# Two sequences' gates side by side on ScalarE, the small gate table first in SyncE's queue, ternary absolute values on ScalarE

## The chip, the cores and the metric

The program runs on the 8 cores of one Trainium2 chip. Every core runs the same code on two of the sixteen sequences of a batch; weights and tables are read whole by each. The metric is the device time of the slowest core in microseconds, the median of several executions. TensorE (PE), VectorE (DVE), ScalarE (ACT), GpSimd (POOL) and SyncE (SP) each run their own instructions strictly in the order in which they are written; semaphores are the only thing that ties them together.

## The reference, cut to what matters

Four blocks, each with a residual: a gated linear recurrence, a feed-forward layer whose weights are looked up from 16 values, an attention over features, and a feed-forward layer with ternary weights. `x` is 16 x 256 x 256.

```python
x = x + recurrence(layernorm(x))
x = x + ffn_lut(layernorm(x))
x = x + feature_attention(layernorm(x))
x = x + ffn_ternary(layernorm(x))

# recurrence
gate_x = sigmoid(block_diagonal(x, ig_w) + ig_b)
gate_a = sigmoid(block_diagonal(x, ag_w) + ag_b)
log_a = -8.0 * gate_a * softplus(a_param)
a = exp(log_a)
multiplier = where(t == 0, 1.0, sqrt(1.0 - exp(2.0 * log_a)))
h[t] = a[t] * h[t-1] + x[t] * gate_x[t] * multiplier[t]
# ffn_lut: w = lut[idx] for gate, up, down;  down(silu(gate(x)) * up(x))
# ffn_ternary: groups of 64 weights: q = clip(round(w / mean|w|), -1, 1) * mean|w|
#   h = silu(gate(x)) * up(x);  proj(rms_norm(h))
```

## The kernel before, in words

Each core holds its 512 tokens as four tiles of 128 (two per sequence; `b` is the sequence, 0 or 1). The program is one list of small steps for each engine, written out as calls: `masks(l, e)`, `lookup(l, e)` and so on. A step waits on its semaphores and then issues one or a few instructions; what stands behind it on that engine waits too.

- **Looked-up weights.** 9 lookups `l`, each of 4 steps `e`. DMA brings the index tile `idx[l % 4]` (`load_idx`, SP). For every `e`, VectorE makes a mask (`masks`, L809: index equal to entry), TensorE multiplies it with the spread table (`lookup`, L1237, 12 small matmuls, into bank 4 or 5), ScalarE rounds the bank to `fw_hi` or `fd_hi` (`lookup_high`, L461), VectorE subtracts for `fw_lo` or `fd_lo` (`lookup_low`, L814). Six mask buffers and two banks are the ring: a mask waits for TensorE to be through with the one six before it, and `lookup(l, 0)` waits for `lookup_low(l - 2)`. The table itself is made on VectorE from 16 values that come with the gates' weights in `gate_s` (`gate_bias`, `table_parts`, `table_spread`, L719 to L734).
- **Gates.** Per sequence: layer norm (`ln_stats`, `ln_mean`, `ln_var` on VectorE, `ln_pow` and `ln_shift` on GpSimd, `ln_norm_even` on VectorE and `ln_norm_odd` on ScalarE), transposes (`ln_turn`), `ln_copy`, two gate products (`gate`), four `gate_tanh` (L466), `decay` and `decay_square` (exp, L472 and L478), `clamp_square` (L818), the square root `multiplier` (L484), `first_step` (L828, writes 0.5 into column 0), `normalized_x` (L833), two scans (`recurrence`, L838), `turn_back` (L1255) and `add_to_x(1, b)` (L773).
- **First feed-forward.** `f_up(m, b)`, 12 matmuls for each of 6 tiles `m` (6 for the last), `f_silu`, `f_mult`, `f_high`, `f_low`, `f_down(m, b)`. `f_up(m, b)` with `m` of 2 and up waits for `f_mult(m - 2, b)`.
- **Attention.** `qk_product`, `scores`, `s_max`, `s_bias`, `s_exp`, `s_recip`, `p_norm`, `weighted`, `values`, `attended`.
- **Ternary feed-forward.** Six weight pieces `q`, in two buffers: `load_ternary` (a DMA that GpSimd issues), `ternary_abs` (L856), `ternary_sum` (TensorE), `ternary_mean` (ScalarE), seven VectorE steps from `ternary_clamp` to `ternary_add`, `ternary_out`. Then `t_up`, `t_silu`, `t_mult`, `t_high`, `t_square`, `t_low`, `t_down`.

ScalarE's functions live in tables. A change from tanh and exp to sqrt, from sqrt to silu and so on puts an ACT_TABLE_LOAD in front of the activation; the compiler places it. The lines that a page of the profile shows for helpers: L1201 is every product built by `products`, L1219 is `ln_turn`, L1290 `ternary_sum`.

What sets the order is the written order alone. The old order takes sequence 0 through its gates, root and scans, then starts its feed-forward, and fits the gates of sequence 1 in between; its root comes after the first silu.

## Time and profile before

| | us |
|---|---|
| median of 3 runs | 136.61 (136.39 to 136.65) |
| the profiled execution's own time | 136.32 |
| its span, slowest core (0 and 3 alike) | 134.7 |
| spans of the other cores | 131.5 to 133.4 |
| TensorE busy | 118.4 (88%) |
| VectorE busy | 108.9 (81%) |
| ScalarE busy | 76.7 (57%) |
| GpSimd busy | 31.6 (23%) |

The span runs from a core's first instruction to its last; 1.6 us of the execution's time lie around it. The busy shares are averages over very different stages: VectorE is without a break from 7 to 37 us, TensorE from 38 to 78 us. A row of the timeline gives start, length, engine, line, operation, tiles and, in brackets, the idle time in front and what ended it. Lengths of neighbours overlap, so what an instruction costs a full engine is the step from one start to the next.

### The profile page before, as it was taken

To read this page: it belongs to the slowest core of one execution; us is meant where nothing else is said; L and a number is where in the kernel's file an instruction comes from. 1 tells how busy PE (TensorE), PEld (TensorE's weight loads), DVE (VectorE), ACT (ScalarE), POOL (GpSimd) and SP (SyncE) were. 2 spreads that over 40 slices of the span, in tenths; PEclk is the share of its full clock that TensorE was granted. 3 is DMA by queue.
4 is the path that set the end of the run, shared out by engine and by line. 5 is a ranking of instruction groups with operands and counts; after the bars stand their busy time and mean duration, and the time that the engine had idled before them with its cause. 6 is when DMAs were issued, how large, how long until landed. Compare 5 with 4: busy or idle time off the path is not lost.

```text
span 134.7 us, 3641 instructions; the slowest of 8 cores (131.5 to 134.7 us)
## 1 busy us (share of the span) xinstructions
PE 118.4 (88%) x1009; PEld 87.6 (65%) x1014; DVE 108.9 (81%) x275; ACT 76.7 (57%) x159; POOL 31.6 (23%) x57
## 2 busy tenths in 40 slices
PE   4958997967799999999999997998499898999990
PEld 1313553435366588889958975656288797899980
DVE  3089999999989999998995458997585999976812
ACT  0050499899329925537655095625817986697700
POOL 4264350002400001204001003016000274245620
PEclk9999999999999999999999999999959999999999
DMA  1896899934000000004003100060600000000022
GB/s 47 208 280 254 199 231 171 307 120 156 7 0 5 0 0 7 0 0 73 10 0 58 23 0 7 0 78 0 78 0 0 0 5 2 2 0 5 0 78 78
DMA packets 5298, 8.39 MB, mean 62 GB/s; under 512 B 544, under 2 KB 3616, under 8 KB 5280
## 3 DMA queue, kind: packets, MB, share of 16 engines
q1 hardware_dynamic: 3504, 6.55, 16.2%
q0 software_dynamic: 1632, 1.57, 8.4%
q8 instruction: 9, 0.15, 0.4%
q10 hardware_dynamic: 144, 0.04, 0.2%
q14 instruction: 9, 0.07, 0.1%
HBM read 9.21 MB, written 0.52 MB: 72 GB/s over the span
## 4 chain that ended last, share of the span: by engine, by line
PE 54%; DVE 15%; issue 13%; ACT 5%; DMA 4%; POOL 4%; DVEq 2%; ACTq 0%; POOLq 0%
PE bank L1201 45%; PE bank L1237 6%; DMA idx<-gu_idx 4%; DVE mask L809 4%; POOL ln_rs L363 3%; PE bank L1364 2%; PE bank L1219 1%; ACT q_s L502 1%; DVE xr L773 1%; POOL ln_nr L368 1%; DVE fw_lo L814 1%; DVE ln_mv L784 1%; DVE f_sh L920 1%; DVE th_lo L924 1%; ACT L536 1%
## 5 line engine op out<-in xcount | busy, mean ns | idle before, releaser
L809 DVE TENSOR_SCALAR mask<-idx,entry 128x2048 bf16<-128x2048 int16 (+1 forms) x36 | 24.6, 718 | 4.4 <-DMA idx<-gu_idx 4.2
L1237 PE MATMUL bank<-mask,table 128*32 128x512 bf16 (+1 forms) x432 | 24.3, 369 | 3.7 <-DVE table L734 2.0
L1237 PEld LDWEIGHTS bank<-mask,table 128*32 128x32 bf16 x432 | 10.5, 96 | 15.2 <-issue 8.2
L363 POOL TENSOR_TENSOR ln_rs<-ln_ve,minus_half 128x2 f32<-128x2 f32 x8 | 8.1, 1011 | 50.6 <-DVE ln_ve L788 50.6
L1201 PE MATMUL bank<-n_hi,tw 128*128 128x256 f32 x64 | 16.8, 299 | 1.0 <-DVE f_sh L920 0.5
L1201 PE MATMUL bank<-n_lo,tw 128*128 128x256 f32 x64 | 15.9, 284 | 0.0
L1201 PE MATMUL bank<-n_hi,fw_hi 128*128 128x256 f32 x44 | 13.5, 308 | 0.3 <-DVE n_lo L800 0.3
L1201 PEld LDWEIGHTS bank<-n_hi,tw 128*128 128x128 f32 x64 | 12.5, 195 | 2.0 <-issue 1.8
L374 POOL TENSOR_TENSOR t_acc<-t_acc,t_sq 128x256 f32<-128x256 f32 x12 | 9.3, 778 | 18.7 <-ACT t_sq L547 18.4
L1201 PEld LDWEIGHTS bank<-n_lo,tw 128*128 128x128 f32 x64 | 12.5, 195 | 0.1
L1201 PE MATMUL bank<-n_lo,fw_hi 128*128 128x256 f32 x44 | 12.4, 282 | 0.0
L1201 PE MATMUL bank<-n_hi,fw_lo 128*128 128x256 f32 x44 | 12.4, 282 | 0.0
L924 DVE TENSOR_TENSOR th_lo<-f_sh,th_hi 128x256 fp32r<-128x256 f32 x16 | 9.7, 618 | 0.5 <-ACT th_hi L540 0.5
L1201 PEld LDWEIGHTS bank<-n_hi,fw_hi 128*128 128x128 f32 x44 | 8.4, 190 | 2.4 <-issue 2.3
L502 ACT ACTIVATE q_s<-bank 128x512 bf16<-128x512 f32 x12 | 7.1, 594 | 4.8 <-remote 4.6
L920 DVE TENSOR_TENSOR f_sh<-f_sh,bank 128x256 f32<-128x256 f32 x16 | 6.6, 416 | 3.4 <-ACT f_sh L536 3.4
L444 ACT ACTIVATE xn<-xr,ln_nr,ln_rs 128x256 f32<-128x256 f32 x8 | 4.8, 601 | 7.8 <-POOL ln_nr L368 7.8
L1201 PE MATMUL bank<-td,th_hi 128*128 128x256 f32 x32 | 8.2, 290 | 0.5 <-ACT td L511 0.5
L496 ACT ACTIVATE fh_hi<-f_sh 128x256 fp32r<-128x256 f32 (+1 forms) x12 | 5.0, 415 | 6.3 <-DVE f_sh L846 6.3
L1201 PEld LDWEIGHTS bank<-n_hi,fw_lo 128*128 128x128 f32 x44 | 8.4, 191 | 0.2 <-issue 0.2
L1201 PEld LDWEIGHTS bank<-n_lo,fw_hi 128*128 128x128 f32 x44 | 8.4, 190 | 0.0
L1226 PE MATMUL bank<-blank 128*128 128x512 bf16 x22 | 6.6, 473 | 1.9 <-DVE blank L708 1.9
(131 smaller groups left out, 289.0 us busy)
## 6 DMA issues: line engine op xcount, KB each, us to landing
idx<-gu_idx SPq DMA_DIRECT2D x4, 512.0 KB, 9.0
idx<-dn_idx SPq DMA_DIRECT2D x3, 512.0 KB, 4.9
q_b<-w_gu POOLq DMA_DIRECT2D x4, 256.0 KB, 6.3
idx<-gr_idx SPq DMA_DIRECT2D x2, 384.0 KB, 6.7
xr<-L_attn_x SPq DMA_DIRECT2D x2, 256.0 KB, 8.6
q_b<-w_pr POOLq DMA_DIRECT2D x2, 256.0 KB, 3.9
out<-xr SPq DMA_DIRECT2D x4, 128.0 KB, 1.7
qkw<-L_attn_Wq SPq DMA_DIRECT2D x1, 256.0 KB, 4.5
```

The lines of the kernel that those rows point to most:

```text
L363: g.tensor_tensor(rs[k][:, tiles(b)], ve[k][:, tiles(b)], minus_half[:], ALU.pow).then_inc(ln_rs[k], 1)
L374: g.tensor_tensor(t_acc[b][:], t_acc[b][:], t_sq[b][m % 2][:], ALU.add).then_inc(t_ac[b], 1)
L444: s.activation(xn[:, t, :], xr[:, t, :], ACT.Identity, scale=rs[k][:, t:t + 1], bias=nr[k][:, t:t + 1]).then_inc(ln_xo[k], 1)
L496: s.activation(fh_hi[0:r, m, seq(b)], f_sh[b][m % FR][0:r, :], ACT.Copy).then_inc(f_hi[b], 1)
L502: s.activation(q_s[q % 2][:, j * LC:(j + 1) * LC], bank[TERN_BANK][:], ACT.Copy, scale=0.5 / GROUP).then_inc(q_mean, 1)
L809: v.tensor_scalar(mask[n % MR][:, :, 0:w], idx[l % IR][:, 0:4 * w].rearrange("p (j w) -> p j w", w=w), entry[:, e:e + 1], None, ALU.is_equ ...
L920: v.tensor_tensor(h, h, bank[T_BANK[b][m % 2]][:, SEQ:2 * SEQ], ALU.mult).then_inc(t_h[b], 1)
L924: v.tensor_tensor(th_lo[:, m, seq(b)], t_sh[b][m % TR][:], f32(th_hi[:, m, seq(b)]), ALU.subtract).then_inc(t_lo[b], 1)
L1201: ins = mm(place, l, r, start=first and ins is None, stop=last and i == len(terms) - 1, skip_group_check=True)
L1226: mm(bank[TERN_BANK][:], blank[:, 0:P], blank[:], start=True, stop=True)
L1237: last = mm(lookup_bank(l)[j * QUAD:(j + 1) * QUAD, :], table[:, e, k, :], mask[n % MR][:, j, 0:w], start=(e, k) == (0, 0), stop=(e, k) == ...
L1364: last = mm(bank[SUM_BANK[b]][:, t:t + 1], part[:, t * P:(t + 1) * P], ones[:], start=part is t_acc[b], stop=part is not t_acc[b])
```

## The change

ScalarE no longer loads `gate_s`; SyncE does, ahead of the first index tile. VectorE makes the spread table before its first mask. Both sequences' tanh and exp stand together on ScalarE, then the two square roots. `first_step` becomes two memsets of GpSimd at the very start, and the exp, clamp and root leave column 0 alone. `ternary_abs` becomes an Abs activation of ScalarE. The orders of all engines are written anew around this.

```diff
         def _(sy):
+            def load_gates():
+                sy.dma_start(gate_s[:], gate_small).then_inc(gate_in, 16)
...
+            load_gates()
             load_idx(0)
             load_x(0)
...
+            def first_step():
+                for b in range(SQ):
+                    g.memset(g_m[b][:, :, 0:1], 0.5).then_inc(g_one, 1)
...
+            first_step()
             spread_rows()
...
             ln_shift(1, 0)
-            load_ternary(0)
             load_ternary(1)
             ln_pow(1, 1)
+            load_ternary(0)
             ln_shift(1, 1)
...
-            def load_gates():
-                act.dma_start(gate_s[:], gate_small).then_inc(gate_in, 16)
...
-                s.activation(g_m[b][:], g_m[b][:], ACT.Sqrt, scale=-0.25, bias=quarter[:]).then_inc(g_root, 1)
+                s.activation(g_m[b][:, :, 1:SEQ], g_m[b][:, :, 1:SEQ], ACT.Sqrt, scale=-0.25, bias=quarter[:]).then_inc(g_root, 1)
...
+            def ternary_abs(q):
+                i = q % 2
+                act.wait_ge(q_in[i], 16 * (q // 2 + 1))
+                s.activation(q_a[i][:], q_b[i][:], ACT.Abs).then_inc(q_abs, 1)
...
             decay_square(1, 0)
-            decay(0, 0)
-            decay(1, 0)
-            multiplier(0)
+            gate_tanh(1, 0, 1)
+            gate_tanh(1, 1, 1)
...
+            multiplier(0)
+            lookup_high(3)
+            multiplier(1)
...
-            def first_step(b):
-
                 dve.wait_ge(g_root, b + 1)
-                v.memset(g_m[b][:, :, 0:1], 0.5).then_inc(g_first, 1)
...
-                v.tensor_scalar(i16(q_a[i][:]), i16(q_b[i][:]), 0x7fff, None, ALU.bitwise_and).then_inc(q_abs, 1)
```

How the rows stand now is best seen engine by engine. ScalarE, from the first tanh of sequence 0 to the second square root. g_ta and g_tx are the tanh results, g_a and g_m the decay and its square, the digit after the name is the sequence, L484 (L491 after) is the root. Before:

```order
8 L466 ACTIVATE g_ta0_59<-bank3,bias_h_119 128x256 x2
9 L466 ACTIVATE g_tx0_58<-bank2,bias_h_119 128x256 x2
10 L461 ACTIVATE fw_hi_49<-bank5 128x512
11 L444 ACTIVATE xn_44<-xr_43,ln_nr1_147,ln_rs1_143 128x256
12 L478 ACTIVATE g_m0_61<-g_ta0_59,decay_2_122 128x256 x2
13 L472 ACTIVATE g_a0_60<-g_ta0_59,decay_1_121 128x256 x2
14 L484 ACTIVATE g_m0_61<-g_m0_61,quarter_123 128x512
15 L461 ACTIVATE fw_hi_49<-bank4 128x512
16 L457 ACTIVATE n_f_45<-bank1 128x2x256
17 L461 ACTIVATE fw_hi_49<-bank5 128x512
18 L466 ACTIVATE g_ta1_69<-bank3,bias_h_119 128x256
```

After:

```order
14 L485 ACTIVATE g_m0_61<-g_ta0_59,decay_2_122 128x255 x2
15 L473 ACTIVATE g_ta1_69<-bank3,bias_h_119 128x256 x2
16 L479 ACTIVATE g_a1_70<-g_ta1_69,decay_1_121 128x256
17 L468 ACTIVATE fw_hi_49<-bank4 128x512
18 L479 ACTIVATE g_a1_70<-g_ta1_69,decay_1_121 128x256
19 L473 ACTIVATE g_tx1_68<-bank2,bias_h_119 128x256 x2
20 L485 ACTIVATE g_m1_71<-g_ta1_69,decay_2_122 128x255 x2
21 L491 ACTIVATE g_m0_61<-g_m0_61,quarter_123 128x2x255
22 L468 ACTIVATE fw_hi_49<-bank5 128x512
23 L491 ACTIVATE g_m1_71<-g_m1_71,quarter_123 128x2x255
24 L468 ACTIVATE fw_hi_49<-bank4 128x384
25 L508 ACTIVATE q_a0_106<-q_b0_104 128x1024
```

Sequence 0's root now has all of sequence 1's tanh and exp in front of it, and the two roots have one round of a lookup between them; behind them stand the first absolute values.

VectorE, its first instructions after the constants. Before:

```order
5 L809 TENSOR_SCALAR mask0_78<-idx0_84,entry_124 128x2048
6 L719 TENSOR_SCALAR bias_h_119<-gate_s_118 128x4
7 L724 CAST lut_part0_125<-gate_s_118 128x4
8 L726 TENSOR_TENSOR lut_part1_126<-gate_s_118,lut_part0_125 128x4
9 L727 TENSOR_TENSOR lut_rest_128<-gate_s_118,lut_part0_125 128x4
10 L729 TENSOR_TENSOR lut_part2_127<-lut_rest_128,lut_part1_126 128x4
11 L780 BN_STATS ln_st1_131<-xr_43 128x6
12 L734 TENSOR_TENSOR table_130<-spread_129,lut_part0_125 128x4x32
```

After:

```order
9 L746 TENSOR_TENSOR lut_part2_127<-lut_rest_128,lut_part1_126 128x4
10 L751 TENSOR_TENSOR table_130<-spread_129,lut_part0_125 128x4x32
11 L751 TENSOR_TENSOR table_130<-spread_129,lut_part1_126 128x4x32
12 L751 TENSOR_TENSOR table_130<-spread_129,lut_part2_127 128x4x32
13 L826 TENSOR_SCALAR mask0_78<-idx0_84,entry_124 128x2048
14 L826 TENSOR_SCALAR mask1_79<-idx0_84,entry_124 128x2048
15 L797 BN_STATS ln_st1_131<-xr_43 128x6 x2
```

The eight small table steps stand in front of the first mask, not between the first and the second.

TensorE, from the end of lookup 5 to the first product of the first feed-forward's neighbours; L1255 is `turn_back`, L1290 `ternary_sum`. Before:

```order
33 L1237 MATMUL bank5<-mask4_82,table_130 32x384 x12
34 L1237 MATMUL bank5<-mask5_83,table_130 32x384 x12
35 L1219 MATMUL bank0<-ident_112,xn_44 128x128 x4
36 L1237 MATMUL bank4<-mask0_78,table_130 32x512 x12
37 L1237 MATMUL bank4<-mask1_79,table_130 32x512 x12
```

After:

```order
41 L1237 MATMUL bank4<-mask3_81,table_130 32x512 x12
42 L1219 MATMUL bank0<-ident_112,xn_44 128x128 x2
43 L1237 MATMUL bank5<-mask4_82,table_130 32x512 x12
44 L1219 MATMUL bank0<-ident_112,xn_44 128x128 x2
45 L1237 MATMUL bank5<-mask5_83,table_130 32x512 x12
46 L1237 MATMUL bank5<-mask0_78,table_130 32x512 x12
47 L1237 MATMUL bank5<-mask1_79,table_130 32x512 x12
```

Directly behind the last row of either list stands `f_up(0, 0)`. It now comes after 32 of the 36 lookup steps, where it came after 26.

## Rows read from the trace of the kernel before

**Rows 1.** Spans and mean granted TensorE clock of the cores.

```profile
core 0: 134.7 us, clock 0.987
...
core 4: 133.4 us, clock 0.996
```

**Rows 2.** Timeline of VectorE, core 0, its first masks and the table steps.

```profile
6.99 0.75 DVE L809 TENSOR_SCALAR mask<-idx,entry 128x2048 bf16<-128x2048 int16 x1 [4.18 <-DMA idx<-gu_idx]
7.66 0.42 DVE L719 TENSOR_SCALAR bias_h<-gate_s 128x4 f32<-128x4 f32 x1
...
10.47 0.75 DVE L809 TENSOR_SCALAR mask<-idx,entry 128x2048 bf16<-128x2048 int16 x1
```

**Rows 3.** DMA issues: tiles, queue, count, KB each, us to landing (median).

```profile
xr<-L_attn_x SPq DMA_DIRECT2D x2, 256.0 KB, 8.6
...
out<-xr SPq DMA_DIRECT2D x4, 128.0 KB, 1.7
...
gate_s<-gate_small ACTq DMA_DIRECT2D x1, 37.0 KB, 6.0
```

**Rows 4.** Timeline of ScalarE, core 0: tables, gates, roots, a 128x1024 copy.

```profile
17.10 1.28 ACT L466 ACT_TABLE_LOAD   x1 [1.86 <-PE bank L1201]
...
22.90 1.28 ACT L484 ACT_TABLE_LOAD   x1
24.20 0.73 ACT L484 ACTIVATE g_m<-g_m,quarter 128x512 f32<-128x512 f32 x1
...
60.80 1.06 ACT L511 ACTIVATE tw<-q_c 128x1024 fp32r<-128x1024 bf16 x1 [1.03 <-DVE q_c L894]
```

**Rows 5.** Timeline of VectorE, core 0, between 22 and 38 us.

```profile
22.41 2.73 DVE L809 TENSOR_SCALAR mask<-idx,entry 128x2048 bf16<-128x2048 int16 x4
...
26.40 0.42 DVE L856 TENSOR_SCALAR q_a<-q_b 128x1024 int16<-128x1024 int16 x1
26.74 1.27 DVE L838 TENSOR_TENSOR_SCAN g_tx<-g_a,g_x 128x256 f32<-128x256 f32 x2
...
37.69 0.69 DVE L800 TENSOR_TENSOR n_lo<-bank,n_hi 128x512 fp32r<-128x512 f32 x1 [0.52 <-ACT n_hi L457]
```

**Rows 6.** Timeline of TensorE, core 0: warm-up, lookups, first product of the feed-forward.

```profile
1.88 6.62 PE L1226 MATMUL bank<-blank 128*128 128x512 bf16 x22 [1.88 <-DVE blank L708]
...
17.81 3.42 PE L1237 MATMUL bank<-mask,table 128*32 128x512 bf16 x60
...
38.52 0.36 PE L1201 MATMUL bank<-n_hi,fw_hi 128*128 128x256 f32 x1 [0.28 <-DVE n_lo L800]
```

**Rows 7.** Timeline of GpSimd, core 0: its first load of ternary weights.

```profile
14.82 1.31 POOL L322 DMA_DIRECT2D q_b<-w_gu  x2 [1.53 <-DMA idx<-gu_idx]
```

**Rows 8.** Stretches of core 0: window, length, PE busy (records), granted clock, DMA share, GB/s.

```profile
38.50:78.50 40.00, 39.82 (x353) 1.00 0.08 15
78.50:97.10 18.60, 15.40 (x62) 1.00 0.23 30
97.10:99.90 2.80, 2.78 (x8) 0.58 0.00 0
99.90:112.00 12.10, 10.91 (x75) 0.96 0.00 1
```

**Rows 9.** The same stretches by VectorE's busy time, the one before the feed-forward.

```profile
10.50:38.50 28.00, 27.07 (x65) 1.00 0.63 169
```

**Rows 10.** Timeline of TensorE, core 0, where sequence 1's attention ends.

```profile
96.64 0.38 PE L1290 MATMUL bank<-q_a,group_ones 128*128 128x512 bf16 x1 [1.26 <-ACT q_s L502]
97.12 3.35 PE L1201 MATMUL bank<-vow,p_n 128*128 128x256 f32 x8
...
102.50 1.89 PE L1201 MATMUL bank<-pb,vt 128*128 128x256 f32 x8
```

**Rows 11.** The same two products on core 4.

```profile
97.37 1.97 PE L1201 MATMUL bank<-vow,p_n 128*128 128x256 f32 x8
...
101.07 1.89 PE L1201 MATMUL bank<-pb,vt 128*128 128x256 f32 x8
```

More of the change, by code:

```diff
@@ L1090, in _ @@
-            ternary_abs(3)
+            ternary_add(2)
             add_to_x(2, 1)
@@ L1415, in _ @@
             lookup(7, 3)
+            f_up(0, 0)
+            f_up(1, 0)
             lookup(8, 0)
```

490 lines of the change are left out of this document (240 added, 250 removed).

## The prediction

> **What bounds the kernel now.** I looked at the cores first. The two slowest stand at 134.7 us; core 4 has 133.4 us at a higher mean clock [rows 1]. The profiled execution took 136.32 us, so 1.6 us lie around the span, and it stands 0.3 us under the median of 136.61 us. I add 1.6 us to a span and set the result against the median.
>
> Next, the stretches show two regimes. From 10.5 to 38.5 us VectorE is busy 27.07 of 28.0 us [rows 9]: the masks and the gates of sequence 0 set the pace, and TensorE fits in between. From 38.5 to 78.5 us TensorE is busy 39.82 of 40.0 us [rows 8]: the first feed-forward is TensorE's. From 78.5 to 97.1 us it is busy only 15.40 of 18.6 us: the attention chain passes through VectorE, ScalarE and GpSimd, and TensorE waits. Then its granted clock is 0.58 for 2.8 us, and from 99.9 to 112 us it is idle for 1.2 us more. So a microsecond saved on VectorE counts before 38.5 us; after that only TensorE's idle time and clock can be won, some 0.2, 3.2, 1.2 and 1.2 us by stretch, besides a smaller rest at the end.
>
> **The change, part by part.**
>
> *The small table ahead in SyncE's queue.* The gates' table lands 6.0 us after its issue today, beside the large transfers; the shortest landing of the profile is 1.7 us for 128 KB [rows 3]. Issued alone at 1.1 us it should land between 2.8 and 7 us; I take 3.3, since nothing is ahead of it. VectorE, idle 4.18 us before its first mask at 6.99 us, then makes the table in that hole. Between 7.66 and 10.47 us [rows 2] it spends 2.8 us on the table steps and on 0.9 us of layer norm; so 1.9 us of work leave the busy stream. Against that, the first index tile is issued 0.4 us later, and `ln_stats(1, 0)` stands so early that it meets its tile: sequence 0's x lands about 8.6 us after an issue at 1.5 us in the median [rows 3], I charge 0.3 us. Net gain 1.2 us for VectorE, bounds 0 and 1.9. TensorE can use it only partly at once: its warm-up products run until 8.50 us [rows 6].
>
> A rule of the Trainium skill weighs on this: DMA: Bandwidth & Descriptors, Queues, rings and completion order, says that each DMA engine takes turns between the queues that have work, a packet at a time. By that, today's table gets a turn of its own on ScalarE's queue and the move saves only what others had of the turns; the 6.0 us of the row speak against a turn that helps much.
>
> *Absolute values and first_step.* `ternary_abs` costs VectorE 0.34 us from start to start (26.40 to 26.74) [rows 5]. Only piece 0 stood before the feed-forward, so 0.34 us there, and five times 0.34 us later, in stretches where VectorE seldom ends last. The memset is 0.1 us. On ScalarE each is a 128x1024 activation; the nearest row is 1.06 us for a 128x1024 copy [rows 4], 0.95 with overlap, 5.7 us for six. A lower bound is 0.4 us each, if it went at VectorE's rate. Pieces 0 and 1 stand behind the second root, where ScalarE next waits for the second layer norm; that cover hides them. GpSimd's two memsets at the start lie before anything it is waited for.
>
> *Table loads.* Today the root of sequence 0 costs a load at 22.90, the way back to tanh another, the root of sequence 1, behind the first silu, one, and the way back to silu one more. Side by side, the roots need one load and silu one: three fewer, 3 x 1.28 = 3.8 us of ScalarE [rows 4]. The Abs needs none if every table holds it; otherwise up to six come back.
>
> The skill (ScalarE: Activation LUTs, What ACT_TABLE_LOAD costs) puts a switch at 2.66 us, of which 1.38 us are a drain; it would make this saving 8.0 us. The root follows its load by 0.02 us, 1.30 us after the load's start, so the trace shows no drain behind it, and the sum uses 1.28.
>
> *The later root.* This is what the change pays. Sequence 0's root ran at 24.20 us [rows 4]. Its first tanh waited for a table load that began at 17.10 us, right after the gate product [rows 4]. The layer norm in front of it is 0.6 us earlier now, and one lookup step less stands between, so the load begins at about 16.1 and the tanh at 17.4 us. Counted along the new order to the root, ScalarE has 8 tanh at 0.36, 8 exp at 0.49, and 4 copies or norms at 0.49: 8.8 us, with 0.4 us of waiting for GpSimd's `ln_shift(1, 1)`; then the load, 1.28. That gives 27.9 us. It is 3.7 us later than today. VectorE, however, has work until then: it reaches `normalized_x(0)` after 23 masks at about 28.9 us, so the root is there about 1 us ahead. This margin is thin.
>
> *What stands before `f_up(0, 0)`.* VectorE's start of `ln_low(2, 0)` is 37.69 us, after 0.5 us idle [rows 5]. New in front of it: six masks at 0.67 (2.73 us for four) = 4.0; one `lookup_low`, 0.6; the gates of sequence 1, which are `gated_x` 0.6, clamp 0.33, `normalized_x` 0.6 and two scans 1.2 = 2.7. That is +7.3; off come 1.2 + 0.44 + 0.5. So +5.2 us, and the first product moves from 38.52 to 43.7 us. But by then TensorE has done six lookups more at 12 x 0.057 = 0.68 us [rows 6], 4.1 us, and `turn_back(1)` and two sums of 0.45 us each in all: 5.0 us. Loss at this point 0.2 us, bounds a gain of 1 us and a loss of 2.
>
> *First feed-forward.* TensorE stays full in both orders; `f_mult(0, 0)` comes at about 48.6 us, just when two `f_up` and three lookups have been worked off. There is 0.2 us of idle to win; I take 0.2. Bounds -1 and +0.5.
>
> *Attention.* Sequence 1 is no longer far behind sequence 0. The last `f_down` of sequence 1 now stands before `scores(0)`, so its residual and layer norm begin about 3 us earlier, and `scores(1)` is no longer behind `values(1)`. Today the wait at the end is for `ln_turn(4, 0)`, `ln_turn(4, 1)` and a ternary sum, together 2.9 us between 93.3 and 97.12 us, the last 1.26 [rows 10]. With VectorE's ternary steps of piece 3 ahead of all this and not in it, the layer norm and softmax of the two come due within a microsecond of the products before them: 0.7 us of wait. In exchange `ln_turn(3, 3)` stands before `weighted(0)` and waits behind the exp's table load: 0.7 us. Net gain 1.5; bounds 0 and 3.2, all the idle there is.
>
> *Ternary feed-forward.* `attended(1)` stands one step earlier, so the fourth layer norm of sequence 1 begins before the second `t_mult`; and `ternary_add(4)` is through before it is asked for. Of the 1.2 us idle and the 0.5 us that 0.96 of the clock costs I take 1.1. Bounds 0 and 1.7.
>
> *The clock.* After the waits of 93 to 97 us core 0 ran the products of `weighted(1)` at a granted clock of 0.58; of the two levels that is mostly 1.2 GHz. From there to `attended(1)` it took 5.38 us, against 3.70 on core 4, whose clock did not fall [rows 10, 11]: 1.7 us. With the wait shorter it may stay up. The slowest core is the worst of eight, and new short waits come at the start, so I charge half of it, 0.9 us.
>
> **The sum.** From core 4, which lost nothing to the clock: 133.4 + 0.2 - 0.2 - 1.5 - 1.1 = 130.8 us, plus 0.9 for the clock = 131.7 us; with the 1.6 us around it 133.3, I say 133.2 us, 2.5% under the median. By the bounds: everything won is 128.6 + 1.6 = 130.2; nothing won, and the full clock loss, is 137.6 or so.
>
> **Rivals.** *The late root holds VectorE up: slower.* VectorE works in order: if the root of sequence 0 is not there at 28.9 us, it stands at `normalized_x(0)`, with all masks from (5, 3) on behind it, and TensorE runs dry. It decides from ScalarE being more than 1 us late. The way to that is GpSimd: `ln_pow(1, 1)` waits behind `load_ternary(1)`, which waits for the fourth index tile at 14.82 us [rows 7], and `ln_shift(1, 1)` behind the second load of 0.65 us. The attention weights are now asked for 1.3 us earlier, beside that tile. Every microsecond beyond the margin is one of the end. At 5 us late, 4 are passed on. With the half clock loss that is 133.4 + 0.2 + 4 + 0.9 + 1.6 = 140.1, less the 2.8 us that the later stages win: 137.3 us. Up to 3.3 us passed on, the change still breaks even. For it: the thin margin and 3.7 us of later root. Against: GpSimd's load took 1.31 us for both, and 5 us need several such delays.
>
> *The gain goes back: little change.* The attention's waits may only change place (`ln_turn(3, 3)`, `weighted(0)` for 0.7), and a clock fall come anyhow: 133.4 + 0.2 + 1.7 - 0.5 + 1.6 = 136.4; with one layer-norm wait won, 135.5 us. For it: the idle of this stretch is a chain of handoffs that no instruction of the change shortens, and the ScalarE work taken out lies where TensorE has plenty. Against: the order of the two sequences is really another.
>
> *The load order does nothing.* If the small table lands at 6 to 7 us as before, since it is latency and not its turn, VectorE starts at 7 us with the same 1.9 us of work: 133.2 + 1.2 = 134.4 us. It lies inside the range.
>
> **Chances.** The forecast with its neighbourhood, 131 to 134.8 us: 0.66, with the last rival in it. Little change, 134.8 to 136.8: 0.17. Slower by the late root or some wait like it: 0.13. Better than all this, the clock never falling: 0.04. The range of 130.8 to 136.6 us holds a little over 0.8. This kernel's runs agree within about 0.2%, which is what can be told from no change. Faster by more than that 0.82, within it 0.04, slower 0.14.
>
> **What would show each step.** The `gate_s` landing under 3 us after issue and VectorE's first mask at 7.4 us with the second right behind it. Six table loads where there were nine, and none before an Abs. The root of sequence 0 at 28 us, and no idle time of VectorE before L833's `normalized_x`. First `n_hi,fw_hi` product at 43 to 44 us. The idle time before `weighted(1)` under 1 us and the product itself at 94 to 95 us. A clock under 1.00 in some stretch of the slowest core would say that the half I charged was the whole. Wrong would make it a wait of several microseconds before `normalized_x(0)`, or idle TensorE between 44 and 76 us.

## The result, and the profile after

The changed kernel takes 137.26 us (137.13 to 137.65), beside 136.61 us (136.25 to 136.67) for the kernel before on the same chip. The ratio is 1.0058, with a 95% interval of 1.0038 to 1.0079: slower by 0.6%, where 2.5% faster was forecast. The profiled execution took 137.26 us too, and its slowest core spans 135.7 us, so the same 1.6 us lie around it. Executions in which one half of the chip's cores ran over 1% longer than the other at a lower clock, or whose time lay over 1.5% above the kernel's fastest, are left out of the ratios and of the experiments' medians. Against [rows 1], spans and clocks of three of its eight cores:

```profile
core 0: 133.9 us, clock 1.000
...
core 2: 134.3 us, clock 1.000
...
core 7: 135.7 us, clock 0.987
```

Cores 0 to 2 have a full clock, cores 3 to 7 all stand at 0.987. Core 7 in stages (window, length, busy time with records of PE, PEld, DVE, ACT and POOL, granted clock, DMA share, GB/s), which answers to [rows 8]:

```profile
44.90:78.40 33.50, 33.50 (x273) 28.50 (x270) 28.24 (x67) 18.63 (x38) 3.51 (x6) 1.00 0.10 18
78.40:98.00 19.60, 17.68 (x65) 12.30 (x64) 11.91 (x30) 10.53 (x21) 3.52 (x6) 0.91 0.24 28
98.00:101.00 3.00, 2.11 (x11) 1.75 (x12) 2.14 (x7) 2.62 (x6) 0.07 (x1) 1.00 0.00 0
101.00:115.00 14.00, 13.21 (x93) 11.56 (x92) 13.11 (x30) 11.17 (x25) 5.51 (x6) 1.00 0.01 1
```

The first feed-forward is as full as before. The place of the clock's fall has moved: from behind 97 us, at a ternary sum's wait, to behind 85 us. In each of the five executions of the changed kernel two to five cores have a mean clock of 0.987, and one of them is the slowest. The start, in VectorE's timeline of core 7 (as [rows 2]), and the first table load of ScalarE:

```profile
2.95 0.25 DVE L736 TENSOR_SCALAR bias_h<-gate_s 128x4 f32<-128x4 f32 x1
...
4.04 0.80 DVE L751 TENSOR_TENSOR table<-spread,lut_part 128x128 bf16<-128x128 bf16 x3 [0.17 <-DVE lut_part L746]
7.53 1.42 DVE L826 TENSOR_SCALAR mask<-idx,entry 128x2048 bf16<-128x2048 int16 x2 [2.68 <-DMA idx<-gu_idx]
```

```profile
2.93 1.28 ACT L438 ACT_TABLE_LOAD   x1 [2.93 <-DMA gate_s<-gate_small]
```

The DMA issues say the same (as [rows 3]):

```profile
gate_s<-gate_small SPq DMA_DIRECT2D x1, 37.0 KB, 1.8
```

The small table lands 1.8 us after its issue instead of 6.0, and the two first masks stand side by side. ScalarE has six table loads where it had nine, and none of them stands before an Abs. The roots, on ScalarE and where VectorE takes them (as [rows 4, 5]), and TensorE's first product (as [rows 6]):

```profile
27.70 1.28 ACT L491 ACT_TABLE_LOAD   x1
29.00 0.73 ACT L491 ACTIVATE g_m<-g_m,quarter 128x510 f32<-128x510 f32 x1
...
30.11 0.71 ACT L491 ACTIVATE g_m<-g_m,quarter 128x510 f32<-128x510 f32 x1
```

```profile
28.41 1.68 DVE L826 TENSOR_SCALAR mask<-idx,entry 128x1536 bf16<-128x1536 int16 x3
30.00 0.68 DVE L846 TENSOR_TENSOR g_x<-g_x,g_m 128x512 f32<-128x512 f32 x1
```

```profile
44.85 0.39 PE L1201 MATMUL bank<-n_hi,fw_hi 128*128 128x256 f32 x1
```

VectorE does not stop before `normalized_x(0)`, but the root is over at 29.73 and VectorE comes at 30.00: 0.3 us of margin. The first product starts at 44.85 us. And the attention on core 7's TensorE, from `values(0)` on, where [rows 10] showed the waits of the kernel before:

```profile
80.26 1.89 PE L1201 MATMUL bank<-n_f,vow 128*128 128x256 f32 x8
81.98 0.38 PE L1290 MATMUL bank<-q_a,group_ones 128*128 128x512 bf16 x1
83.03 0.41 PE L1219 MATMUL bank<-ident,xn 128*128 128x128 f32 x2 [0.67 <-DVE xn L812]
84.64 0.41 PE L1219 MATMUL bank<-ident,xn 128*128 128x128 f32 x2 [1.20 <-ACT xn L451]
85.02 0.38 PE L1290 MATMUL bank<-q_a,group_ones 128*128 128x512 bf16 x1
85.25 3.17 PE L1201 MATMUL bank<-vow,p_n 128*128 128x256 f32 x8
88.22 4.12 PE L1201 MATMUL bank<-qkw,n_f 128*128 128x512 f32 x8
...
99.55 1.95 PE L1201 MATMUL bank<-vow,p_n 128*128 128x256 f32 x8
```

`weighted(0)` begins 5.0 us after `values(0)`, where core 4 of the kernel before has 3.0 (79.05 to 82.07). Then it takes 3.17 us instead of 1.97. The steps of ScalarE in the same time:

```profile
78.98 1.06 ACT L523 ACTIVATE tw<-q_c 128x1024 fp32r<-128x1024 bf16 x1 [3.09 <-DVE q_c L902]
81.59 1.28 ACT L532 ACT_TABLE_LOAD   x1 [1.55 <-DVE sc_bi L915]
82.89 0.47 ACT L532 ACTIVATE p_e<-bank,sc_bi 128x256 f32<-128x256 f32 x1
...
83.80 0.59 ACT L451 ACTIVATE xn<-xr,ln_nr,ln_rs 128x256 f32<-128x256 f32 x1
```

ScalarE is idle for 3.09 us, then for 1.55, and only then loads the exp's table, between the softmax bias and the exps. `ln_norm_odd(3, 1)` stands behind the exps, and `ln_turn(3, 3)` waits for it. In the kernel before, the same load on core 4 was

```profile
77.43 0.60 ACT L502 ACTIVATE q_s<-bank 128x512 bf16<-128x512 f32 x1 [3.42 <-PE bank L1290]
78.04 1.28 ACT L520 ACT_TABLE_LOAD   x1
```

while TensorE was at work on the last `f_down`, up to 78.8 us. The exps did not have to wait for the softmax bias there. This load is the suspicion that the experiments came to, by a detour. Stage by stage, core 4 of before against cores 0 (full clock) and 7 of after, in us:

| from, to | before, core 4 | after, core 0 | after, core 7 |
|---|---|---|---|
| `f_up(0, 0)` to `values(0)` | 40.43 | 35.38 | 35.41 |
| `values(0)` to `weighted(0)` | 3.02 | 5.00 | 4.99 |
| `weighted(0)` to `weighted(1)` | 15.30 | 12.60 | 14.30 |
| `weighted(1)` to `t_up(0, 0)` | 1.61 | 2.62 | 2.62 |
| `t_up(0, 0)` to the end | 34.4 | 33.5 | 33.5 |

### The profile page after: what moved, and what is told of

The parts are those of the page before. It is cut to its first block, busy times and chain, and to the rows that moved or that the text cites. A ratio compares the mean times of both kernels' runs of the same rounds, so it can differ in the third digit from the quotient of the medians.

```text
span 135.7 us, 3643 instructions; the slowest of 8 cores (133.0 to 135.7 us)
## 1 busy us (share of the span) xinstructions
PE 121.5 (90%) x1014; PEld 87.1 (64%) x1014; DVE 107.5 (79%) x267; ACT 78.0 (57%) x162; POOL 32.3 (24%) x59
## 3 DMA queue, kind: packets, MB, share of 16 engines
q0 software_dynamic: 1632, 1.57, 8.8%
## 4 chain that ended last, share of the span: by engine, by line
PE 51%; issue 18%; DVE 13%; ACT 7%; DMA 4%; DVEq 2%; POOL 2%; ACTq 1%; SPq 0%; POOLq 0%
PE bank L1201 40%; PE bank L1237 7%; DMA idx<-gu_idx 4%; DVE mask L826 3%; PE bank L1219 2%; DVE ln_st L797 1%; PE bank L1364 1%; DVE xr L790 1%; PE bank L1290 1%; ACT p_e L532 1%; POOL ln_rs L372 1%; ACT fw_hi L468 1%; ACT xn L451 1%; DVE g_tx L851 1%; ACT g_tx L473 1%
## 5 line engine op out<-in xcount | busy, mean ns | idle before, releaser
L1237 PE MATMUL bank<-mask,table 128*32 128x512 bf16 (+1 forms) x432 | 25.3, 369 | 2.4 <-DVE fw_lo L831 1.4
L372 POOL TENSOR_TENSOR ln_rs<-ln_ve,minus_half 128x2 f32<-128x2 f32 x8 | 7.6, 946 | 52.3 <-DVE ln_ve L805 52.3
L1201 PE MATMUL bank<-n_hi,fw_hi 128*128 128x256 f32 x44 | 13.0, 296 | 0.0
L383 POOL TENSOR_TENSOR t_acc<-t_acc,t_sq 128x256 f32<-128x256 f32 x12 | 10.6, 880 | 8.6 <-ACT t_sq L559 8.0
L932 DVE TENSOR_TENSOR th_lo<-f_sh,th_hi 128x256 fp32r<-128x256 f32 x16 | 9.1, 591 | 0.9 <-ACT th_hi L552 0.7
L1219 PE MATMUL bank<-ident,xn 128*128 128x128 f32 x32 | 6.2, 284 | 4.1 <-ACT xn L451 2.6
L1226 PE MATMUL bank<-blank 128*128 128x512 bf16 x22 | 7.6, 524 | 1.9 <-DVE blank L725 1.9
L1219 PEld LDWEIGHTS bank<-ident,xn 128*128 128x128 f32 x32 | 3.4, 141 | 7.6 <-issue 7.5
```

The source lines that it names most:

```text
L372: g.tensor_tensor(rs[k][:, tiles(b)], ve[k][:, tiles(b)], minus_half[:], ALU.pow).then_inc(ln_rs[k], 1)
L383: g.tensor_tensor(t_acc[b][:], t_acc[b][:], t_sq[b][m % 2][:], ALU.add).then_inc(t_ac[b], 1)
L932: v.tensor_tensor(th_lo[:, m, seq(b)], t_sh[b][m % TR][:], f32(th_hi[:, m, seq(b)]), ALU.subtract).then_inc(t_lo[b], 1)
L1201: ins = mm(place, l, r, start=first and ins is None, stop=last and i == len(terms) - 1, skip_group_check=True)
L1219: last = nc.tensor.transpose(bank[LN_BANK[k][b]][:, at:at + P], xn[:, t, f * P:(f + 1) * P], ident[:])
L1226: mm(bank[TERN_BANK][:], blank[:, 0:P], blank[:], start=True, stop=True)
```

## The experiments

Ratios are to the kernel before, measured beside each, with 95% intervals.

**Parts of the change alone.** First the small table, put into the kernel before:

```diff
+            load_gates()
             load_idx(0)
             load_x(0)
...
-            masks(0, 0)
             gate_bias()
             table_parts()
+            table_spread(0)
+            table_spread(1)
+            table_spread(2)
+            masks(0, 0)
...
```

> The kernel before with only the first part of the change: gate_s loaded by SyncE ahead of the first index tile, and the table steps of VectorE ahead of its first mask. Theory (1.5 us of work leave VectorE's busy stream, the first mask comes 0.4 us later): f_up(0, 0) 1.0 us earlier than before, the whole 0.6 to 1.2 us faster, 135.4 to 136.0 us. Rival (the index tile is late by as much as is saved, or TensorE's warm-up hides it): within 0.3 us of before.

Measured: 135.87 us, 0.995 (0.992 to 0.998). On the profiles, with the mean of eight cores: first mask at 6.83 us instead of 6.00 (the eight cores of before range from 5.0 to 7.1), `f_up(0, 0)` at 37.95 instead of 37.96. The table steps leave the busy stream, and the index tile comes 0.8 us later behind the small table. For the first product it is worth nothing, where 1.0 us was expected; the 0.5% of the whole has no place in the profile that I could find.

The same with Abs on ScalarE:

```diff
+                s.activation(q_a[i][:], q_b[i][:], ACT.Abs).then_inc(q_abs, 1)
-                v.tensor_scalar(i16(q_a[i][:]), i16(q_b[i][:]), 0x7fff, None, ALU.bitwise_and).then_inc(q_abs, 1)
```

> The kernel before with the small table first in SyncE's queue and the table steps ahead, and besides all six absolute values as activations on ScalarE, each where ScalarE is idle in the trace of before. Theory (VectorE gives up 0.34 us before f_up(0, 0), the rest is hidden): 0 to 0.5 us faster than the kernel with the table first alone, 135.4 to 135.9 us. Rival (0.95 us on ScalarE delays sequence 1's gates or an exp): 0.5 us or more slower than it.

Measured: 136.0 us, 0.998 (0.994 to 1.001); `f_up(0, 0)` at 37.58 in the mean, 0.37 earlier, close to the 0.34 of the forecast. But from there to `values(0)` it takes 40.86 instead of 40.28 us, and `values(0)` comes 0.2 us later; `weighted(0)` then comes 2.7 us behind it, 0.5 sooner than without the Abs. The end doesn't show a gain beyond the scatter. The other way round, the changed kernel with the absolute values back on VectorE, two of them behind the scans:

```diff
+            ternary_abs(0)
+            ternary_abs(1)
             masks(5, 3)
```

> The changed kernel with ternary_abs back on VectorE as a bitwise and, in the old form: pieces 0 and 1 behind add_to_x(1, 0), piece 2 behind f_mult(2, 1), 3 behind f_low(3, 1), 4 and 5 behind p_norm. Theory (VectorE sets the pace up to f_up(0, 0), and the two absolute values that now stand before it cost it 0.34 us each): f_up(0, 0) 0.7 us later, the end 0.3 to 0.8 us later than in the changed kernel. Rival (the six activations of 0.95 us on ScalarE are what delays the attention): 0.5 us or more faster than the changed kernel.

Measured: 138.74 us, 1.015 (1.010 to 1.021); `f_up(0, 0)` 38.7 us behind the first mask instead of 37.6. Three cores (0, 1, 6) have a clock under 1.00 between 24 and 46 us; on the other five it is 38.3 us, the 0.7 us of the forecast. In the attention the clock falls on seven cores instead of five. From `weighted(1)` to `t_up(0, 0)` it takes 2.13 us on every core instead of 2.62. So Abs on ScalarE is a gain in the new order as a whole, though it costs 0.5 us at that place.

The roots' table loads, in the kernel before. The square root is left out, so the values are not the reference's; the order and the sizes stay:

```diff
-                s.activation(g_m[b][:], g_m[b][:], ACT.Sqrt, scale=-0.25, bias=quarter[:]).then_inc(g_root, 1)
+                s.activation(g_m[b][:], g_m[b][:], ACT.Identity, scale=-0.25, bias=quarter[:]).then_inc(g_root, 1)
```

> The kernel before with the square root replaced by a linear activation of the same size (Identity with the same scale and bias): the values are not the reference's, the order and the sizes of all work are, and the table loads for the root and back are gone. It prices what laying the roots side by side can give at most. Theory (ScalarE is not what ends last in that stage, VectorE and TensorE are): within 0.5 us of before. Rival (ScalarE's loads are on the path): 1.5 us or more faster than before.

Measured: 136.27 us, 1.0003 (0.997 to 1.004). In the old order the roots' loads, whose saving is the most visible of the change, are worth nothing to the end.

**Moving the waits.** `weighted(0)` ahead of the turns of sequence 1 in the changed kernel:

```diff
             ternary_sum(3, 0)
+            weighted(0)
             ln_turn(3, 2)
             ln_turn(3, 3)
             ternary_sum(3, 1)
-            weighted(0)
```

> The changed kernel with TensorE's two transposes of sequence 1's third layer norm and the ternary sum behind them moved behind weighted(0). Theory (the place of these transposes costs time, because they wait for ScalarE, whose norm stands behind the exp's table load): the idle times of 0.67 and 1.20 us ahead of them go, weighted(0) starts 1.2 us or more earlier, and the clock, which fell right after these waits on five cores of eight, stays at 1.00 more often; 1.2 to 3 us faster than the changed kernel, 134.3 to 136.0 us. Rival (the wait only changes place, weighted(0) waits for p_norm anyway and the transposes wait later): within 0.4 us of the changed kernel's 137.3 us.

Measured: 139.97 us, 1.025 (1.022 to 1.029). `weighted(0)` still starts 4.9 us behind `values(0)`, now with one wait for VectorE's `p_n` in core 0's timeline of TensorE, and the clock falls on all eight cores:

```profile
79.03 1.89 PE L1201 MATMUL bank<-n_f,vow 128*128 128x256 f32 x8
83.92 3.36 PE L1201 MATMUL bank<-vow,p_n 128*128 128x256 f32 x8 [3.00 <-DVE p_n L923]
```

So the turns were not what held `weighted(0)`: its softmax ends at that time anyhow. Behind it stand the turns and new waits at the lower clock, and `weighted(1)` comes 16.7 us behind `weighted(0)` instead of 12.6 to 14.3. This is slower than theory or rival had it. Next, the scores of sequence 0 and their softmax ahead of the last `f_down`, the residual and layer norm of sequence 1:

```diff
             f_down(4, 1)
-            f_down(5, 1)
             scores(0)
+            f_down(5, 1)
...
+            qk_odd(0)
             ternary_sub(2)
-            qk_odd(0)
+            s_max(0)
+            s_bias(0)
             ternary_add(2)
```

> The changed kernel with scores(0) ahead of the last f_down of sequence 1, as it stood before the change, and the softmax of sequence 0 ahead of sequence 1's residual: on VectorE qk_odd(0) before ternary_sub(2), s_max(0) and s_bias(0) before add_to_x(2, 1), p_norm(0) before ln_norm_even(3, 1); on ScalarE s_exp(0) before ternary_out(2). Theory (weighted(0) waits for the chain scores, s_max, exp table, exp, p_norm, and the change took away the products that covered it): from values(0) to weighted(0) 3 to 4 us instead of 5.0, the clock falls on fewer cores, 1 to 3 us faster than the changed kernel, 134.3 to 136.3 us. Rival (that chain hangs on the ternary steps of VectorE in front of qk_odd, or moves its wait behind it): within 0.5 us of 137.3 us.

Measured: 138.8 us, 1.017 (1.011 to 1.023). Now `ln_turn(3, 2)` waits 2.6 us for the layer norm of sequence 1, and `weighted(0)` begins 6.0 us behind `values(0)`, where 3 to 4 were expected. In a further run (`after_scores_and_low_ahead`, expected 0.5 to 0.9 us faster than this one) `ln_low(4, 0)` stood ahead of two ternary steps besides, and `t_up(0, 0)` ahead of `ternary_sum(5, 0)`. It took 140.8 us, 1.032 (1.027 to 1.037): `t_up(0, 0)` came 1.9 us behind `weighted(1)`, and the stage behind it took 35.1 us instead of 33.5. Sequence 0's whole start pulled ahead of sequence 1's scans:

```diff
             normalized_x(0)
+            recurrence(0, 0)
+            recurrence(1, 0)
             lookup_low(3)
             lookup_low(4)
-            recurrence(0, 0)
-            normalized_x(1)
-            recurrence(1, 0)
-            recurrence(0, 1)
-            recurrence(1, 1)
...
+            normalized_x(1)
             masks(7, 0)
+            ln_low(2, 0)
+            recurrence(0, 1)
+            recurrence(1, 1)
```

> The changed kernel, roots side by side as they are, but behind the roots sequence 0's scans, residual and layer norm go ahead of sequence 1's product and scans on VectorE, and f_up(0, 0) and f_up(1, 0) ahead of turn_back(1) and the lookup steps (7, 1) to (7, 3) on TensorE. Theory (TensorE's loss of 1.3 us up to the feed-forward is idle time beside a full VectorE, so giving it products earlier wins some of it back): the first product at 40 to 42 us instead of 44.9, and values(0) 0.5 to 1.3 us earlier. Rival (the masks are what TensorE lacks, and it only swaps one wait for another): values(0) at the same time within 0.3 us.

Measured: 141.3 us, 1.036 (1.032 to 1.039). `f_up(0, 0)` came at 43.4 us on core 0, 1.4 earlier, but `values(0)` some 3 us later than in the changed kernel, where theory had it earlier and the rival at the same time. And the attention of sequence 0 pulled forward as a whole, its `weighted(0)` with it:

```diff
-            f_up(5, 1)
             qk_product(0)
             qk_product(1)
+            f_up(5, 1)
+            scores(0)
             f_down(4, 1)
             f_down(5, 1)
-            scores(0)
             values(0)
             ternary_sum(3, 0)
+            weighted(0)
             ln_turn(3, 2)
...
```

> The changed kernel with the attention of sequence 0 pulled forward: its qk_product and scores stand between the last f_up and f_down of sequence 1, values(0) and ternary_sum(3,0) directly behind the last f_down, weighted(0) ahead of all four ln_turn of sequence 1; ScalarE and VectorE have the softmax steps of sequence 0 ahead of the last absolute value, ternary_out(2), ternary_add(2) and the residual of sequence 1. Theory (with both sequences bunched, sequence 0's softmax chain of some 6.7 us in series has only half of its cover; the cover is what was lost): weighted(0) begins at most 3.5 us after values(0) instead of 5.0 on the cores, the clock stays at 1.00 on most cores, and the kernel takes 134.3 to 135.8 us, 1.5 to 3 us under the changed kernel. Rival (a chain of handoffs has no better place: waits only change place): weighted(1) and the ternary part start no earlier than in the changed kernel, 137 to 139 us, as the earlier reorderings did.

Measured: 138.09 us, 1.017 (1.007 to 1.026). The clock stayed up (0.996 to 1.000 on every core), `weighted(0)` came 3.6 us behind `values(0)`, and the time was lost in new waits of TensorE on core 0:

```profile
87.60 3.67 PE L1201 MATMUL bank<-qkw,n_f 128*128 128x512 f32 x8 [0.68 <-ACT n_f L464]
91.11 1.89 PE L1201 MATMUL bank<-pb,vt 128*128 128x256 f32 x8
93.81 1.97 PE L1201 MATMUL bank<-qk 128*128 128x256 f32 x8 [0.81 <-DVE qk L907]
```

Four orders, and four times the waits changed place, as the rivals had said, though in three of them the loss was larger than any of these had it. None of these orders of the same steps brought `weighted(1)` forward.

**The clock alone.** Filler products, whose result nobody reads, in TensorE's idle time:

```diff
+            def fill(n, to):
+                for i in range(n):
+                    mm(bank[to][:], blank[:, 0:P], blank[:], start=True, stop=True)
...
             ternary_sum(3, 0)
+            fill(3, 3)
             ln_turn(3, 2)
+            fill(5, 3)
             ln_turn(3, 3)
```

> The changed kernel with eight products of the blank tile, whose result nobody reads, in TensorE's idle times of the attention stage: three ahead of ln_turn(3,2), five ahead of ln_turn(3,3). Nothing else changes. Theory (the fall of the granted clock between 84 and 90 us on five of eight cores is what the idle times before it bring, and is worth 1.3 to 1.7 us on the slowest core): granted clock 1.00 on all cores between 84 and 98 us, spans of 133 to 134.3 us on all, 135.4 to 136.0 us in all, faster than the changed kernel by 1.3 to 1.7 us and than the kernel before by 0.3 to 0.8%. Rival (the fall comes from elsewhere, or the fillers themselves delay what they stand in front of): clock 0.98 on the same cores and 137.0 to 138.5 us.

Measured: 135.80 us, 0.998 (0.995 to 1.002). TensorE of core 7 from 84 to 98 us, first the changed kernel, then this one (length, PE busy, clock, DMA share, GB/s):

```profile
84.00:98.00 14.00, 13.31 (x45) 0.88 0.17 21
```

```profile
84.00:98.00 14.00, 13.12 (x54) 1.00 0.14 19
```

All eight cores have 1.00 there, and `weighted(0)` to `weighted(1)` takes 12.6 us on every one. In ten executions a single core of one shows 0.987, all others 0.995 or more. The other stages are as long as in the changed kernel, so the fillers gave back the clock alone: 0.8% by the ratios, some 1.1 us (1.5 us by the two medians alone, beside which the kernel before took 136.61 and 136.38 us). The same in the old order, around `ln_turn(4, 0)` and `ln_turn(4, 1)`, on top of the small table first, without and with Abs on ScalarE:

```diff
+            fill(2, 4)
             ln_turn(4, 0)
+            fill(2, 4)
             ln_turn(4, 1)
+            fill(4, 4)
```

> The kernel before with the small table first in SyncE's queue and the table steps ahead of the first mask (this alone took 135.87 us), and eight products of the blank tile in the waits around ln_turn(4,0), ln_turn(4,1) and ternary_sum(4,0), two, two and four. Theory (idle times ahead of weighted(1) bring the fall of the clock there, worth up to 1.7 us on the cores that have it): no fall between 93 and 101 us on any core, slowest span 132.5 to 133.0 us, 134.1 to 134.8 us in all, 1.2 to 1.8% under the kernel before. Rival (the fillers delay the turns behind them by as much, or the fall has another source): 135.6 to 136.6 us, with clocks under 1.00 as before.

> The run before it (small table first, eight filler products) and the absolute values as activations of ScalarE. Theory (absolute values are off VectorE, which seldom ends last behind 38 us, but cost ScalarE 1 us each): within 0.4 us of the run without them, 134.2 to 135.2 us. Rival (each Abs delays the exps and norms behind it once the clock no longer hides it): 0.6 us or more slower than the run without them.

Measured: 136.12 us, 1.001 (0.996 to 1.005), and 136.02 us, 1.000 (0.996 to 1.004). Theory had 134.1 to 135.2 us for the two; here the fillers gained nothing. In the profile of the first, the late fall is gone: from `weighted(1)` to `t_up(0, 0)` it takes 1.6 us on all eight cores, where three cores of before needed 2.8 to 3.1. But `weighted(0)` to `weighted(1)` is 0.5 us longer on all eight, so the products stood in the way of the turns, and three cores (0, 1, 7) have a lower clock earlier, between 24 and 38 us, where no filler stands; cores 3, 5 and 7 of the kernel before have such an early fall too. Core 0:

```profile
24.00:38.00 14.00, 12.13 (x167) 0.88 0.44 151
```

**The exp's table load.** A one-column exp behind `qk_even(0)`, in ScalarE's idle 3.1 us, draws the load there:

```diff
+            def table_ahead(f):
+                act.wait_ge(qtr, 1)
+                s.activation(ahead[:], quarter[:], f)
...
             qk_even(0)
+            table_ahead(ACT.Exp)
             ternary_out(2)
             s_exp(0, 0)
```

> The changed kernel without filler products, with the same one-column exp behind qk_even(0). Theory (a shorter wait before weighted(0) is also less reason for the clock to fall): granted clock 1.00 on at least five of eight cores between 84 and 98 us, 135.0 to 136.0 us, 0.9 to 1.6% under the changed kernel. Rival (any wait of over 1 us there brings the fall, and the load was covered): falls on as many cores as in the changed kernel, 136.5 to 137.5 us.

Measured: 134.82 us, 0.990 (0.986 to 0.994): faster than the kernel before, with one instruction of 0.20 us more. ScalarE of core 0, then TensorE:

```profile
75.96 1.28 ACT L538 ACT_TABLE_LOAD   x1
77.25 0.20 ACT L538 ACTIVATE ahead<-quarter 128x1 f32<-128x1 f32 x1
79.03 1.06 ACT L524 ACTIVATE tw<-q_c 128x1024 fp32r<-128x1024 bf16 x1 [1.58 <-DVE q_c L908]
81.66 0.47 ACT L533 ACTIVATE p_e<-bank,sc_bi 128x256 f32<-128x256 f32 x1 [1.57 <-DVE sc_bi L921]
```

```profile
83.08 0.41 PE L1225 MATMUL bank<-ident,xn 128*128 128x128 f32 x2 [0.88 <-DVE xn L818]
83.68 0.41 PE L1225 MATMUL bank<-ident,xn 128*128 128x128 f32 x2 [0.19 <-ACT xn L452]
84.05 0.38 PE L1296 MATMUL bank<-q_a,group_ones 128*128 128x512 bf16 x1
84.28 1.97 PE L1207 MATMUL bank<-vow,p_n 128*128 128x256 f32 x8
```

The wait for ScalarE's `xn` is 0.19 instead of 1.20 us, `weighted(0)` comes 4.0 us behind `values(0)` on every core, and no core has a fall between 84 and 98 us. Against the kernel before, the mean span of the eight cores is only 0.4 us shorter (132.7 and 133.1), the slowest 1.2 (133.5 and 134.7): most of the 1.0% is that no core loses its clock. The 1.57 us that the exps now wait for the softmax bias of VectorE remain; in the old order they did not wait for it. With the fillers and the exp together:

> The changed kernel with the eight filler products (135.80 us), and a one-column exp behind qk_even(0) on ScalarE, whose result nobody reads, so that the exp's table load falls into ScalarE's idle 3.1 us and not between the bias and the exps of sequence 0. Theory (the table load is a link of the softmax chain of sequence 0, which alone sets the start of weighted(0)): exps 1.3 us earlier, weighted(0) 3.7 to 4.2 us after values(0) instead of 5.0, everything behind it 0.8 to 1.3 us earlier, 134.5 to 135.0 us. Rival (the four ln_turn and the layer norm of sequence 1 end as late as the softmax, so the load was covered): weighted(0) at most 0.3 us earlier, 135.5 to 136.1 us.

Measured: 135.69 us, 0.995 (0.992 to 0.999): 0.9 us worse than without fillers, where 134.5 to 135.0 us was expected. `weighted(0)` comes 4.5 us behind `values(0)`; with the wait gone, the fillers are in the way. The control is the kernel before with the same edit:

```diff
             f_silu(5, 1)
             f_high(5, 1)
+            table_ahead(ACT.Exp)
             ternary_mean(2, 0)
```

> The kernel before with the same one-column exp, here behind the last f_high of sequence 1, in ScalarE's idle 3.4 us ahead of ternary_mean(2,0). Theory (in the old order the table load lay under the two last f_down of TensorE; the new order took that cover away, so the load was a cost of the new order and not of the kernel): only the idle time before weighted(0) is to be had, 0.7 us, and the two exps that end before it still need their residual neighbours; 135.7 to 136.3 us, 0.2 to 0.6% under the kernel before. Rival (the load costs any order its 1.3 us, and the change gains nothing by its order): 134.8 to 135.4 us, as the changed kernel with the same edit.

Measured: 136.60 us, 1.002 (1.000 to 1.003). On core 5 the load now runs at 71.97 us and the exps at 75.86 us, where before the same core had them at 76.38 and 77.67 us:

```profile
71.97 1.28 ACT L526 ACT_TABLE_LOAD   x1
...
75.86 0.47 ACT L521 ACTIVATE p_e<-bank,sc_bi 128x256 f32<-128x256 f32 x1
```

`weighted(0)` still comes 3.0 us behind `values(0)`, and not even the expected 0.2 to 0.6% were won. The load is free in the old order. A second load drawn forward, that of `t_silu(0, 0)`:

```diff
             ternary_mean(5, 0)
+            table_ahead(ACT.Silu)
             t_silu(0, 0)
```

> The changed kernel with the one-column exp behind qk_even(0) (134.82 us), and a one-column silu behind ternary_mean(5,0), in ScalarE's idle 0.6 us ahead of the load for t_silu(0,0). Theory (TensorE waits 0.38 us for the first t_mult and later 1.08 us for another, both behind t_silu): t_silu(0,0) 0.6 us earlier, the first of the two waits gone, 134.4 to 134.8 us, faster than the kernel before by 1.2 to 1.6%. Rival (this load is covered by t_up(1,0) and attended(1)): the same as without it, 134.6 to 135.1 us.

Measured: 134.90 us, 0.990 (0.987 to 0.993), the rival's case. `t_silu(0, 0)` starts 0.5 us earlier, and the product behind it at the same 103.98 us on core 0. It is covered.

**Two small waits.** The changed kernel with fillers, `ln_low(4, 0)` ahead of two ternary steps and `t_up(0, 0)` ahead of `ternary_sum(5, 0)`:

```diff
+            ln_low(4, 0)
             ternary_clamp(4)
             ternary_cut(4)
-            ln_low(4, 0)
...
             weighted(1)
-            ternary_sum(5, 0)
             t_up(0, 0)
+            ternary_sum(5, 0)
```

> The changed kernel with the eight filler products (135.80 us), and ln_low(4,0) ahead of ternary_clamp(4) and ternary_cut(4) on VectorE, t_up(0,0) ahead of ternary_sum(5,0) on TensorE. Nothing else. Theory (the 2.6 us from weighted(1) to t_up(0,0), 1.6 in the kernel before, are two short waits that each have another engine's ternary step in front): 1.9 us there instead of 2.6, the end 0.6 to 0.8 us earlier, 135.0 to 135.3 us. Rival (t_up(0,0) then waits later for what ternary_sum(5,0) should have given): 135.6 to 136.2 us.

Measured: 137.7 us, 1.009 (1.006 to 1.012). `t_up(0, 0)` came 1.9 us behind `weighted(1)`, as meant, and then TensorE waited 1.74 us for a `t_mult`, where in the changed kernel it waits 0.38:

```profile
105.28 0.36 PE L1201 MATMUL bank<-n_hi,tw 128*128 128x256 f32 x1 [1.74 <-DVE f_sh L928]
```

Last, whether VectorE's work alone sets the start. The clamp, done on one column:

```diff
-                v.tensor_scalar(g_m[b][:, :, 1:SEQ], g_m[b][:, :, 1:SEQ], 1.0, None, ALU.min).then_inc(g_min, 1)
+                v.tensor_scalar(g_m[b][:, :, 1:2], g_m[b][:, :, 1:2], 1.0, None, ALU.min).then_inc(g_min, 1)
```

> The changed kernel with the eight filler products (135.80 us), with the clamp of the squared decay done on one column only; it leaves out the clamp of the other 254 and so takes two times 0.35 us off VectorE ahead of the first feed-forward. Theory (VectorE's work alone sets the start of the first feed-forward in the changed order, and TensorE is full from there on, so that a microsecond of VectorE there is one of the end): f_up(0,0) 0.6 to 0.7 us earlier behind the first mask (36.9 instead of 37.5 us), 135.1 to 135.3 us. Rival (what stands before f_up(0,0) is a chain of handoffs, or the later feed-forward waits on masks instead): the end moves by under 0.2 us.

Measured: 136.13 us, 0.999 (0.996 to 1.003); `f_up(0, 0)` 37.6 us behind the first mask, as with the clamp. VectorE of core 0:

```profile
25.61 0.69 DVE L831 TENSOR_TENSOR fw_lo<-bank,fw_hi 128x512 fp32r<-128x512 f32 x1 [0.31 <-ACT fw_hi L468]
...
28.41 1.68 DVE L826 TENSOR_SCALAR mask<-idx,entry 128x1536 bf16<-128x1536 int16 x3 [0.17 <-PE bank L1242]
30.00 0.68 DVE L846 TENSOR_TENSOR g_x<-g_x,g_m 128x512 f32<-128x512 f32 x1
```

Theory had 0.6 to 0.7 us here. The time freed, two clamps at 0.25 us less, is spent waiting for ScalarE and TensorE, and `normalized_x(0)` stands at 30.00 as in the changed kernel. Up to this step the three engines are level; behind it, where the two absolute values of the other run stood, VectorE's work counts (0.7 us).

## Why the prediction was wrong

- **Table loaded first: net gain 1.2 us. Wrong.** The landing under 3 us and the masks side by side came as said. The sum did not: in the kernel that has this part alone the first mask is 0.8 us later in the mean, where 0.4 was charged, and from it to `f_up(0, 0)` it takes 0.8 us less and not 1.9. At `f_up(0, 0)` the gain is 0.0. Why 1.9 us of VectorE's work gave 0.8 was not tried apart; the run without the clamp shows that work taken out ahead of `normalized_x(0)` turns into waits.
- **What stands before `f_up(0, 0)`.** The counted 7.3 us of new VectorE work less 0.44 and 0.5 is 6.4; the mean over eight cores went from 37.96 to 44.37 us, 6.4 too. That the two agree so well is partly luck: cores 3, 5 and 7 of before had an early fall of the clock in this mean, and without them it is 37.6 us. TensorE's work done in exchange was counted at 5.0 us; `f_up(0, 0)` to `values(0)` is 4.9 us shorter in the mean. So `values(0)` comes 1.5 us later in the mean, 1.2 from core 4 of before to core 7 of after, and not 0.2. What is missing is in the main the 1.2 us above. The 0.2 us of the feed-forward were not won.
- **The later root.** It came at 29.0 instead of 27.9 us, and VectorE at 30.0 instead of 28.9. The step held, since both shifted alike; the margin shrank from 1 us to 0.3. The rival of the late root did not decide: neither of the two signs named for being wrong, a long wait before `normalized_x(0)` and an idle TensorE in the feed-forward, came.
- **Attention: net gain 1.5 us. This is the step that failed.** The gain was there: from `weighted(0)` to `weighted(1)` it takes 2.7 us less at full clock, where 2.2 were counted on. The charge was not: `weighted(0)` comes 2.0 us later behind `values(0)`, where the forecast had 0.7 for the wait "behind the exp's table load", and 1.0 us was lost before `t_up(0, 0)`, for which it had no term. In all a loss of 0.3 us. The load had been counted as one of those that stay, and what covered it was not asked: in the old order TensorE had the last `f_down` to do, in the new one both sequences stand at their softmax together. Moved off the chain it gave back 1.6% (from a ratio of 1.0058 to 0.990), some 2.2 us. Of these 1.0 was the wait (5.0 to 4.0 us); the rest, 1.2, is about the 1.1 that the fillers won from the clock alone. The other 1.0 us of the later `weighted(0)` stays open; the exps wait for a softmax bias that stands behind sequence 1's residual on VectorE, and the one order that put it ahead lost elsewhere. Of the 1.0 before `t_up(0, 0)` the Abs on ScalarE is 0.5, as the run with it on VectorE shows.
- **Ternary feed-forward: 1.1 us.** Measured 0.9.
- **The clock: half of 1.7 us.** The slowest core paid all of it, in another place: 14.3 against 12.6 us. It is right that the worst of eight cores decides; halving the price was not. The fall comes behind the new waits before `weighted(0)`, and goes when they are filled or shortened. That these same waits, on cores 0 to 2, brought no fall is not explained.
- **Table loads.** Six for nine, and none before an Abs, as said. Their saving had been given no term in the sum, and the run without roots agrees.
- **The bounds.** They were added up wrongly. With the bounds of the parts, everything won is 133.4 less 1.0, 0.5, 3.2 and 1.7, that is 127.0, and 128.6 us with the 1.6 around it, not 130.2. Nothing won, with the full clock loss, is 136.7 us, or 139.7 with the losses that the parts before the attention allowed, not 137.6. The measured 137.26 lies between these.

From core 4 of before to core 7 of after the table adds up: 133.4 + 1.2 + 2.0 - 2.7 + 1.0 - 0.9 = 134.0, and with 1.7 for the clock 135.7 us. The forecast had - 1.5 for the middle three of these, which come to + 0.3, and 0.9 for the clock. The rival "the gain goes back" named this mechanism and gave 136.4 us for it; it still held the start at + 0.2. The rule of the Trainium skill that the forecast named (DMA: Bandwidth & Descriptors, Queues, rings and completion order), that an engine takes turns between its queues, let one expect that the table's place in the queue matters little; for the table itself the trace says otherwise, 1.8 instead of 6.0 us. The Trainium skill (ScalarE: Activation LUTs, What ACT_TABLE_LOAD costs) gives 2.66 us for a switch with its drain. The loads of the moved exp took 1.28 us, at 75.96, with the activation at 77.25: no drain in these traces either.

## What to carry to other kernels

When a change brings two chains side by side, list every fixed cost that one of them used to pay under the other's work, table loads first, and ask for each what covers it now. A load that the compiler puts in front of an activation goes wherever that function is first called, so a one-column call in an idle stretch places it: here some 2.2 us by the ratios for one instruction, and nothing where the load was covered. Price a clock fall in full on the slowest core if the change makes a new wait of a microsecond ahead of a long product, and try to remove the wait before filling it.
